# Layer-norm statistics of two batches per instruction, and a reordered step 2

### Which function is being tuned?

```python
h = maximum(layernorm(x), 0)
A = relu((adj + adj.T) * 0.5);  D = sum(A, axis=1);  d = D ** -0.5
x = x + relu((eye(N) - d[:, None] * A * d[None, :]) @ (h @ W_l0))
h = maximum(layernorm(x), 0)
h0, h1, h2 = h @ W[0], h @ W[1], h @ W[2]
x = x + diag(adj) * h0 + triu(adj, 1) @ h1 + tril(adj, -1) @ h2 + bias

def layernorm(x):  # over the 128 features
    return (x - mean(x)) / sqrt(var(x) + 1e-5)
```

### Which lines change?

The statistics instruction gives, for each partition, count, mean and count times variance of the even elements, then the same three of the odd ones. The new kernel hands it two batches of a tile, read alternately (one element of the first, one of the second, 512 bytes apart), so that the even elements are one batch and the odd ones the other. The aggregation over even and odd is gone, and with it one wait; the division by the count goes into the instruction that adds epsilon. In step 2, hTh on ACT and hTl on DVE are placed earlier; the statistics of xp for step 2 are at the end of step 1; the power and the negated mean of step 2 come earlier too.

```diff
+                two = self.st[:, :, :].rearrange("p u (e s) -> p u e s", e=2)
+                self.mean, self.spread = two[:, :, :, 1], two[:, :, :, 2]
...
+            def two_batches(src, u):
+                return src[:, 2 * u * F:2 * (u + 1) * F].rearrange("p (e f) -> p f e", e=2)
...
-                for b in range(HB):
-                    last = V.bn_stats(nrm.st[:, b, :], src[:, b * F:(b + 1) * F])
+                for u in range(HB // 2):
+                    last = V.bn_stats(nrm.st[:, u, :], two_batches(src, u))
                 last.then_inc(st, 1)
                 step_wait(dve, st, seen)
-                for b in range(HB):
-                    last = V.bn_aggr(nrm.mv[:, b, :], nrm.st[:, b, :])
-                last.then_inc(mv, 1)
-                wait(dve, mv, seen)
-                V.tensor_scalar(nrm.ve[:, :], nrm.mv[:, :, 1], EPS, None, ALU.add).then_inc(ve, 1)
+                V.tensor_scalar(nrm.two(nrm.ve[:, :]), nrm.spread, 1.0 / F, EPS, ALU.mult, ALU.add).then_inc(ve, 1)
...
# stats0 (the start): the same, and the wait on s0_st only for every second tile
...
# ACT, body
                 if 1 <= c <= 2:
                     normal_xp(t)
+                if c == 2:
+                    high_hT(t)
                 if c < LAST - 1:
                     split_hi(nxt, 0)
...
-                if 2 <= c < L1 + 2:
-                    wait(act, hT, t.of(1, -1))
-                    wait(act, g_ok, t.of(4, -8))
-                    A(hTh[:, :], psZ[:, :], ACT.Copy).then_inc(hThi, 1)
+                if 3 <= c < L1 + 2:
+                    high_hT(t)
...
# DVE, body
-                if c < NB:
-                    wait(dve, ld_xp, t.of(16, 16))
-                    stats(npn, xp, p_st, p_mv, p_ve, t.of(1, 1))
+                if c < NB and c != 2:
+                    stats_xp(t)
                 split_lo(t, NQ - 1)
-                if c == 1:
-                    dve.wait_ge(p_rs, 2)
+                if 1 <= c <= 2:
+                    dve.wait_ge(p_rs, c + 1)
                     neg_mean(npn, p_nm)
...
                 if c < NB - 1:
                     sum_T(nxt, 0)
-                if 2 <= c < NB:
+                if c == 2:
+                    low_hT(t)
+                if 3 <= c < NB:
                     wait(dve, p_rs, t.of(1, 1))
                     neg_mean(npn, p_nm)
...
                 if 1 <= c <= L1:
                     wait(dve, e_rs, t.of(1, 0))
                     neg_mean(ne, e_nm)
+                if c == 1:
+                    stats_xp(nxt)
...
# POOL, body
-                if c == 1:
-                    pool.wait_ge(p_ve, 2)
+                if 1 <= c <= 2:
+                    pool.wait_ge(p_ve, c + 1)
                     power(npn.rs[:, :], npn.ve[:, :], mhalf[:, 0:HB]).then_inc(p_rs, 1)
```

More of the change, by code:

```diff
@@ L95, in __init__, with two, mean_of @@
             def __init__(self, n, at=ctx, w=HB):
-                self.st, self.mv = sb(n + "_st", [P, w, 6], at=at), sb(n + "_mv", [P, w, 2], at=at)
+                self.st = sb(n + "_st", [P, w // 2, 6], at=at)
                 self.ve, self.rs, self.nm = (sb(n + k, [P, w], at=at) for k in ("_ve", "_rs", "_nm"))
+                two = self.st[:, :, :].rearrange("p u (e s) -> p u e s", e=2)
+                self.mean, self.spread = two[:, :, :, 1], two[:, :, :, 2]
+            def two(self, ap):
+                return ap.rearrange("p (u e) -> p u e", e=2)
+            def mean_of(self, b):
+                return self.st[:, b // 2, 3 * (b % 2) + 1:3 * (b % 2) + 2]
         Xh = sb("Xh", [P, NB, W], F32R)
@@ L162, in build @@
         cap = ctx.enter_context(nc.semaphore("cap"))
-        s0_st, s0_mv, s0_ve, s0_rs, s0_nm, s0_h = sems("s0_st", "s0_mv", "s0_ve", "s0_rs", "s0_nm", "s0_h")
+        s0_st, s0_ve, s0_rs, s0_nm, s0_h = sems("s0_st", "s0_ve", "s0_rs", "s0_nm", "s0_h")
         s0_hd = ctx.enter_context(nc.semaphore("s0_hd"))
@@ L173, in build @@
         cur_ok, hsum, z_ok, r1_ok, x1_ok = sems("cur_ok", "hsum", "z_ok", "r1_ok", "x1_ok")
-        e_st, e_mv, e_ve, e_rs, e_nm, h2_ok, hT, hThi, hTlo = sems(
-            "e_st", "e_mv", "e_ve", "e_rs", "e_nm", "h2_ok", "hT", "hThi", "hTlo")
+        e_st, e_ve, e_rs, e_nm, h2_ok, hT, hThi, hTlo = sems(
+            "e_st", "e_ve", "e_rs", "e_nm", "h2_ok", "hT", "hThi", "hTlo")
         xb_ok, g_ok, gev, tev = sems("xb_ok", "g_ok", "gev", "tev")
-        p_st, p_mv, p_ve, p_rs, p_nm, p_h = sems("p_st", "p_mv", "p_ve", "p_rs", "p_nm", "p_h")
+        p_st, p_ve, p_rs, p_nm, p_h = sems("p_st", "p_ve", "p_rs", "p_nm", "p_h")
         lxh_ok, lxl_ok, g2h_ok, g2l_ok, slot_hi, slot_lo, acc1, o_ok = sems(
@@ L796, in body, with high_hT @@
                     act.dma_start(strip(g_dram, t, 2), g12[:, :, :].rearrange("p k w -> p (k w)")).then_inc(st_g, 16)
+            def high_hT(t):
+                wait(act, hT, t.of(1, -1))
+                wait(act, g_ok, t.of(4, -8))
+                A(hTh[:, :], psZ[:, :], ACT.Copy).then_inc(hThi, 1)
             def prep(t):
@@ L822, in _, with stats @@
             V = nc.vector
-            def stats(nrm, src, st, mv, ve, seen):
-                for b in range(HB):
-                    last = V.bn_stats(nrm.st[:, b, :], src[:, b * F:(b + 1) * F])
+            def two_batches(src, u):
+                return src[:, 2 * u * F:2 * (u + 1) * F].rearrange("p (e f) -> p f e", e=2)
+            def stats(nrm, src, st, ve, seen):
+                for u in range(HB // 2):
+                    last = V.bn_stats(nrm.st[:, u, :], two_batches(src, u))
                 last.then_inc(st, 1)
                 step_wait(dve, st, seen)
-                for b in range(HB):
-                    last = V.bn_aggr(nrm.mv[:, b, :], nrm.st[:, b, :])
-                last.then_inc(mv, 1)
-                wait(dve, mv, seen)
-                V.tensor_scalar(nrm.ve[:, :], nrm.mv[:, :, 1], EPS, None, ALU.add).then_inc(ve, 1)
+                V.tensor_scalar(nrm.two(nrm.ve[:, :]), nrm.spread, 1.0 / F, EPS, ALU.mult, ALU.add).then_inc(ve, 1)
             def neg_mean(nrm, sem):
-                V.scalar_tensor_tensor(out=nrm.nm[:, :], in0=nrm.mv[:, :, 0], scalar=-1.0, in1=nrm.rs[:, :],
+                V.scalar_tensor_tensor(out=nrm.two(nrm.nm[:, :]), in0=nrm.mean, scalar=-1.0, in1=nrm.two(nrm.rs[:, :]),
                                        op0=ALU.mult, op1=ALU.mult).then_inc(sem, 1)
@@ L862, in stats0 @@
                     normal_done(dve, j - 6)
-                for b in range(HB):
-                    last = V.bn_stats(n0.st[:, o + b, :], hst[:, node(j), b * F:(b + 1) * F])
+                for u in range(HB // 2):
+                    last = V.bn_stats(n0.st[:, o // 2 + u, :], two_batches(hst[:, node(j), :], u))
                 last.then_inc(s0_st, 1)
[L866 to L869, removed]
                 if j % 2:
-                    dve.wait_ge(s0_mv, j + 1)
-                    V.tensor_scalar(n0.ve[:, :], n0.mv[:, :, 1], EPS, None, ALU.add).then_inc(s0_ve, 1)
+                    dve.wait_ge(s0_st, j + 1)
+                    V.tensor_scalar(n0.two(n0.ve[:, :]), n0.spread, 1.0 / F, EPS, ALU.mult, ALU.add).then_inc(s0_ve, 1)
             def normal0(j):
@@ L878, in normal0 @@
                     f = slice(b * F, (b + 1) * F)
-                    last = V.tensor_scalar(hst[:, node(j), f], hst[:, node(j), f], n0.mv[:, o + b, 0:1],
+                    last = V.tensor_scalar(hst[:, node(j), f], hst[:, node(j), f], n0.mean_of(o + b),
                                            n0.rs[:, o + b:o + b + 1], ALU.subtract, ALU.mult)
@@ L944, in _ @@
                     dve.wait_ge(ld_xp, 16)
-                    stats(npn, xp, p_st, p_mv, p_ve, 1)
+                    stats(npn, xp, p_st, p_ve, 1)
                 if XP_MEAN == n:
@@ L1029, in body @@
                                            op0=ALU.mult, op1=ALU.subtract).then_inc(prep_lo, 1)
-                if 2 <= c < L1 + 2:
-                    wait(dve, hThi, t.of(1, -1))
-                    V.tensor_tensor(hTl[:, :], psZ[:, :], hTh[:, :].bitcast(F32), ALU.subtract).then_inc(hTlo, 1)
+                if 3 <= c < L1 + 2:
+                    low_hT(t)
                 if c < NB - 1:
@@ L1036, in body @@
                     wait(dve, x1_ok, t.of(1, 0))
-                    stats(ne, x1[:, pe_, :], e_st, e_mv, e_ve, t.of(1, 0))
+                    stats(ne, x1[:, pe_, :], e_st, e_ve, t.of(1, 0))
                 if c < LAST - 1:
@@ L1060, in body, with stats_xp, low_hT @@
                     slot(t)
+            def stats_xp(t):
+                wait(dve, ld_xp, t.of(16, 16))
+                stats(npn, xp, p_st, p_ve, t.of(1, 1))
+            def low_hT(t):
+                wait(dve, hThi, t.of(1, -1))
+                V.tensor_tensor(hTl[:, :], psZ[:, :], hTh[:, :].bitcast(F32), ALU.subtract).then_inc(hTlo, 1)
             def slot(t):
```

### What did one profiled run look like?

How to read it: one execution, slowest core, us unless ns; L and a number is a source line. 1 busy time by engine, 2 the same in 40 slices (tenths; PEclk the granted TensorE clock), 3 DMA queues, 4 the chain that set the end, 5 groups by cost and what they waited for, 6 DMA issues and landing times.

```text
span 948.3 us, 17218 instructions
## 1 busy us (share of the span) xinstructions
PE 912.0 (96%) x4471; PEld 771.6 (81%) x4471; DVE 556.9 (59%) x1475; ACT 487.0 (51%) x1026; POOL 289.9 (31%) x300
## 2 busy tenths in 40 slices
PE   3689989999999999999999999999999999999998
PEld 2578878888888888888888888888888888888886
DVE  4899767877787766656566656433344333444332
ACT  3887556676676665455545554433333333333331
POOL 4884443444434444434443442111111100000000
PEclk9879989999999999999999999999999999999999
DMA  9995889999999985565556555766666655555552
GB/s 289 327 285 157 294 288 310 330 357 321 332 327 350 331 298 197 178 198 161 160 177 193 165 177 191 238 184 184 190 188 187 190 164 167 164 160 160 167 168 68
DMA packets 179578, 212.69 MB, mean 224 GB/s; under 512 B 13648, under 2 KB 114000, under 8 KB 177488
## 3 DMA queue, kind: packets, MB, share of 16 engines
q1 hardware_dynamic: 136816, 158.18, 55.5%
q10 hardware_dynamic: 42720, 54.01, 16.1%
HBM read 143.99 MB, written 68.16 MB: 224 GB/s over the span
## 4 chain that ended last, share of the span: by engine, by line
PE 88%; DVE 4%; SPq 2%; issue 2%; DMA 2%; ACT 1%; POOL 1%; ACTq 0%; DVEq 0%; POOLq 0%
PE psAcc L586 24%; PE psAcc L585 24%; PE psAcc L584 24%; PE psA L460 3%; PE psG L555 2%; PE psG L557 2%; PE psG L556 2%; PE psZ L495 2%; PE psW L430 1%; SPq L265 1%; PE psA L491 1%; DMA colb<-in_adj 1%; PE psAcc L598 1%; PE psAcc L597 1%; PE psAcc L596 1%
## 5 line engine op out<-in xcount | busy, mean ns | idle before, releaser
L650 ACT ACTIVATE Lh<-C 128x512 fp32r<-128x512 f32 x256 | 161.5, 631 | 298.5 <-PE psAcc L586 251.5
L584 PE MATMUL psAcc<-Yh,Lh 128*128 128x512 f32 x512 | 200.9, 392 | 0.0
L586 PE MATMUL psAcc<-Yh,Ll 128*128 128x512 f32 x512 | 200.1, 391 | 0.0
L585 PE MATMUL psAcc<-Yl,Lh 128*128 128x512 f32 x512 | 199.9, 390 | 0.0
L584 PE MATMUL psAcc<-Xh,Lh 128*128 128x512 f32 x496 | 199.5, 402 | 0.2 <-issue 0.2
L586 PE MATMUL psAcc<-Xh,Ll 128*128 128x512 f32 x496 | 194.3, 392 | 0.0
L585 PE MATMUL psAcc<-Xl,Lh 128*128 128x512 f32 x496 | 194.0, 391 | 0.0
L853 DVE TENSOR_TENSOR Ll<-C,Lh 128x512 fp32r<-128x512 f32 x128 | 90.3, 705 | 164.4 <-ACT Lh L650 164.3
L586 PEld LDWEIGHTS psAcc<-Yh,Ll 128*128 128x128 f32 x512 | 96.1, 188 | 20.3
L585 PEld LDWEIGHTS psAcc<-Yl,Lh 128*128 128x128 f32 x512 | 96.2, 188 | 18.8
L584 PEld LDWEIGHTS psAcc<-Yh,Lh 128*128 128x128 f32 x512 | 96.2, 188 | 18.7
(11 more groups left out here) (140 smaller groups left out, 1335.9 us busy)
## 6 DMA issues: line engine op xcount, KB each, us to landing
C<-at_dram SPq DMA_DIRECT2D x128, 256.0 KB, 2.7
at_dram<-AT SPq DMA_DIRECT2D x16, 1088.0 KB, 5.5
s_dram<-C ACTq DMA_DIRECT2D x64, 256.0 KB, 5.5
R<-in_adj SPq DMA_DIRECT2D x64, 256.0 KB, 5.9
g_dram<-g ACTq DMA_DIRECT2D x32, 512.0 KB, 4.1
C<-s_dram SPq DMA_DIRECT2D x64, 256.0 KB, 3.9
C<-in_adj SPq DMA_DIRECT2D x60, 256.0 KB, 5.3
t_dram<-x ACTq DMA_DIRECT2D x32, 256.0 KB, 2.3
```

The lines of the kernel that those rows point to most:

```text
L584: mm(acc, lh, rh[:, k, :], start=k == 0, stop=False)
L585: mm(acc, lh, rl[:, k, :], start=False, stop=False)
L586: mm(acc, ll, rh[:, k, :], start=False, stop=c < L1 and k == NB - 1).then_inc(used, 1)
L650: A(Lh[:, q, :], C[:, q, :], ACT.Relu if s.c < L1 else ACT.Copy).then_inc(lhi, 1)
```

### How fast was the old version?

| what | before |
|---|---|
| time, median of 3 runs | 950.09 us |
| the profiled execution: its own time | 950.06 us |
| the profiled execution: its span | 948.3 us |
| busy: PE, DVE, ACT, POOL | 912.0, 556.9, 487.0, 289.9 us |
| DVE busy from 40 to 60 and from 60 to 80 us | 15.85 and 19.38 of 20 us |
| PE busy from 140 to 353 us (steps 3 to 15) | 213.00 of 213 us |
| PE idle up to 560 us, put down to loads of adj columns | 12.1 us, 5 times |
| the same, put down to DVE sring | 4.2 us, 4 times |
| on the chain from 56 to 126 us: DVE n_st, np_st (twice), np_mv (twice) | 0.79, 0.79 twice, 0.39 twice |
| transpose of h2 in step 2 (PE L495): start and length | 117.78, 0.60 us |

### Did it help?

About level: a run takes 0.33% less time than it did.

The changed kernel took 946.52 us, the median of 11 runs (945.49 to 948.81), and the kernel before, on the same chips, 949.85 us (947.51 to 952.49). The ratio is 0.9967, with a 95% interval of 0.9958 to 0.9977: about 3.3 us less. The profiled execution took 946.79 us with a span of 945.1 us, 3.2 us under the span before.

The account below looks back on a forecast made before the run. It took PE as the bound from about 125 us on, with gains only in the start and step 2. 950.1 - 2.9 (stall) - 2.4 (clock) - 0.4 (start) gave about 944.4 us, range 940.8 to 949.0.

Parts of the forecast that it names:

- its main cause: Step 2, called the larger part of the gain: PE's 3.18 us wait before it turns xp, released by hTl.
- The stall: Step 2, before PE turns xp: nearly the whole 3.18 us wait goes; 2.9 us in the sum.
- hTl near 121 us: Step 2: with statistics moved to end of step 1 and hTh/hTl first, hTl comes about when PE arrives.
- The step that failed: Step 2: moving the statistics of xp, begun only at 116.47 us, to the end of step 1.
- The clock: 15 us after step 2's wait, granted clock 0.82: without the wait 2.7 us come back; 2.4 in the sum.
- The start: Before step 1: shorter DVE statistics give 0.2 to 1.2 us, of which 0.4 is counted.
- two tiles on the chain behind 57 us: In the start: two tiles where DVE's saving of 0.1 to 0.6 us per tile shortens the chain.
- most tiles: In the start: most tiles lie where PE waits for loads; only two lie on the chain.
- The price of the read: DVE, per tile: two alternate reads estimated at 0.7 us, 1.2 at half rate, against about 1.3 before.
- The rival: Alternate read costs 2 us per tile; start loses 12 us on DVE, kernel near 953 us; slower: 0.11.
- all that lies behind 125 us: From about 125 us on PE has no gap worth naming, so DVE work saved there is off the path.

### Why was the prediction right in its direction and its main cause, and missed 2 us of the gain?

**The main cause.** The kernel became 3.3 us faster because a wait of PE in step 2 fell from 3.18 to 0.77 us, and because the half-speed clock that followed the wait is gone. PE waits there before it transposes xp into a PSUM buffer, until DVE has read the buffer's former content for hTl (the low part of the second layer's input; hTh, on ACT, is the high part). With only the order of step 2 changed, the kernel took 947.35 instead of 949.64 us; with only the new statistics, 948.37 us, as they shorten the same chain in step 2. In the traces the wait is 1.74 us with the first half alone, 2.37 with the second alone and 0.77 with both; by the times alone the intervals of these three kernels overlap.

**The stall.** The prediction had hTl near 121 us, about when PE arrives, and counted 2.9 us. It ended at 122.0, and 2.41 us were gained. The step that failed was that the statistics of xp could run at the end of step 1: the load of xp was not there. DVE, which works through its list in order, stood 2.63 us for it, and z of step 2 and the negated mean slid behind. With the statistics put back into step 2 and the rest of the new order kept, the stall was 0 and the stretch from step 1 to step 2 took 14.54 instead of 15.47 us (the kernel 945.19 us). The earlier place of hTh and hTl, with the power and the negated mean before them, was the half that counted; the earlier statistics cost time, 0.5 to 1.1 us by the traces. The trace of before could have told it: there the load was issued at 107.4 us, and the loads of xp took a median of 6.6 us from issue to landing.

**The clock.** The prediction read 2.7 us from the granted clock of 0.82 over the 15 us behind the stall and counted 2.4. The clock is 1.00 there now. From step 2 to step 3 PE needs 19.38 - 17.79 = 1.59 us less, and with the new wait of 0.85 us in that stretch added back, 2.44. That this meets the 2.4 so well is in part luck of the profile: with the new statistics in the start alone, the order of step 2 as before and a stall of 3.25 us, the same stretch took 18.30 us, 1.08 less than in the trace of before. That the half-speed clock is gone is shown, its worth only to about 1 us.

**The start.** The prediction counted 0.4 us from two tiles on the chain behind 57 us. None of it is seen: with the new statistics in the start alone the kernel took 949.51 us, against 949.47 for the kernel before (ratio 0.9997, 0.9987 to 1.0007). A gain of 0.4 us lies inside that interval, so it isn't excluded; only one above 1.2 us is. What PE no longer waited for DVE (4.2 to 0.7 us in the changed kernel), it waited longer for the loads of adj (12.1 to 15.2 us). The prediction said this of most tiles, and the runs give no sign that those two differ. A chain followed back from the end names the last releaser, not how close behind the second one is.

**The price of the read.** The estimate for two alternate reads of a tile was 0.7 us at full rate and 1.2 at half; a pair took 0.77 us. From the start of the statistics to the variance with epsilon it is 1.05 us in the changed kernel and 1.56 with the old statistics in the same place, 0.51 us less per tile, within the 0.1 to 0.6 that the prediction had. The rival, in which the read costs 2 us and makes the kernel slower, did not come.

**What the sum left out.** Two terms, together 1.7 us. First, a new wait of 0.85 us in step 2, until ACT has moved g, products of the second layer, out of their PSUM buffer. It comes with the full clock: g is copied out 5.1 to 5.8 us after the start of the transpose in every one of the eight traces, but PE waits for it only in the five with hTh and hTl early (0.7 to 1.4 us), where the clock is 1.00; in the other three PE runs at half speed for a while behind the stall and arrives later. This is read from the traces and was not tried by itself. Second, 0.9 us in steps 8, 10 and 12: the timing between DVE and GpSimd moved so that DVE's add of x and xe began 0.15 us behind GpSimd's sum and took 1.78 instead of 0.69 us, ahead of hTl, for which PE waits. With the sum held until the add is done, every add took 0.69 us and the 12 steps 200.24 instead of 201.11 us; with the add put first, the next two-tile operation of DVE took 1.79 us in its stead, in all 13 of these steps, and the kernel 951.36 us. The prediction had said of all that lies behind 125 us that DVE's work there is off the path. That may hold for work saved, but not for work that comes late: hTl ended 1.3 us ahead of PE's transpose in steps 7 and 9, but only 0.15 us ahead in step 8, where PE came 0.29 us late. PE has about 1 us to spare there, and no more.

In numbers, by the two traces: 2.41 (stall) + 2.44 (clock) - 0.85 (wait for g) - 0.90 (collisions) + 0.10 (the rest) = 3.20 us. The prediction's sum had 5.7: 0.5 too much for the stall, 0.4 for the start, and 1.7 for the two terms that it left out.

### What carries over to other kernels?

Before an operation is moved ahead in an engine's in-order list, find when its input lands; an early place in which the engine stands for a load delays all that is behind it. A stall is worth more than its length if the granted clock falls behind it, so the row of the clock after the stall belongs into the sum, with a wide range: stalls of 3.18 and 3.25 us made the step behind them 2.7 and 1.6 us longer than the 16.69 of a step without a stall. When DVE and GpSimd both read two SBUF tiles in the same stretch, look at the longest instance of each DVE operation, not at its mean: a change in who starts first turned 0.69 into 1.78 us here.

### What did the runs show of the hardware?

- DVE's add of two SBUF tiles that begins behind GpSimd's sum of two SBUF tiles waits for it: 1.78 us, with an end 0.56 us after the end of the sum (1.37 us). If DVE begins first, it takes 0.69 us and the sum 1.59 to 1.76 instead of 1.30. The low split, with two SBUF inputs too, went from 0.75 to 1.79 us; hTl, with one input in PSUM, kept its 0.68 us inside the sum. The Trainium skill, "SBUF — State Buffer", section "Who interferes with whom", says that the two engines share a port pair as an exclusive lock, so that the later one blocks fully. The trace agrees for DVE's add (1.78 against 0.69 us, its end behind that of the sum); the sum that comes second grows by 0.3 to 0.5 us only.
- Reading two rows alternately, 512 bytes apart, cost DVE 142 ns for 128 more elements (420 against 278 ns), 1.11 ns each. A contiguous operation costs (690 - 285) / 384 = 1.05 ns each, by the add of 128x512 (0.690 us) and the subtraction of 128x128 (0.285) in the trace of before, which are other operations. The Trainium skill, "SBUF — State Buffer", section "Door 1: The DMA port swizzle", says that each access that crosses to a new 16-byte line pays a penalty; for this instruction no such price is seen beyond the 0.06 ns an element between these two figures, and the measurement decides.
- The same stall does not always cost the same clock. After 3.18 us of idle PE (before) the clock from 122 to 142 us was 0.83; after 3.25 us, with the new statistics in the start alone, 0.91; after 2.37 us, with the new statistics everywhere, 0.91; after 1.74 us, with the new order alone, 1.00. The marks of steps 2 and 3 lie 19.38, 18.30, 18.18 and 18.31 us apart, the last with the wait of 1.36 us for g.
- The mark in the start differs by 2.3 us from profile to profile (91.34 to 93.66 us) among five kernels whose start has the same code, so one profile can't tell a gain of 1 us there.
